# Attention 2's maxima product in 64x64 tiles, sums and FFN bias in fours, third FFN scale apart, two normalisations on GpSimd, new orders

## The chip, the cores and the metric

The kernel runs as one program on the 8 NeuronCores of one Trainium2 chip. Each core takes 8 of the 64 batch entries, and no core speaks to another. The metric is the device time in microseconds (us) of the slowest core, the median of several executions.

Five instruction streams run on a core: PE (TensorE, matmuls; its weight loads are shown as PEld), DVE (VectorE), ACT (ScalarE), POOL (GpSimd) and SP (SyncE, which here only issues DMAs). Each executes its own queue in the order in which it was written, and waits on semaphores that the others increment. An instruction that waits holds up everything behind it in its queue.

## The reference

The input `x` is 64 x 64 x 256. Four residual layers follow, each with a LayerNorm (no affine part) in front and a tanh gate behind:

```
x = x + tanh(g_xattn[0]) * attention1(layernorm(x), ctx, ctx)      # 32 query heads, 8 key heads, head size 8
x = x + tanh(g_ffn[0])   * bitffn(layernorm(x), ...)               # 256 -> 2 x 1024 -> 256
x = x + tanh(g_xattn[1]) * attention2(layernorm(x), ctx, ...)      # 16 heads, latent keys of 64, RoPE
x = x + tanh(g_ffn[1])   * experts(layernorm(x), ...)              # 8 experts of 176, the best 2

def bit_linear(x, w, b):
    scale_x = 127.0 / clip(max(abs(x), axis=-1), 1e-05)
    x_dq = clip(round(x * scale_x), -128, 127) / scale_x
    gamma_w = clip(mean(abs(w)), 1e-05)
    w_dq = clip(round(w / gamma_w), -1, 1) * gamma_w
    return x_dq @ w_dq.T + b
bitffn(x) = bit_linear(silu(bit_linear(x, gate_w, gate_b)) * bit_linear(x, val_w, val_b), out_w, out_b)
```

Both attentions are a softmax over 64 keys; attention 2's scores come from products of small matrices (`Wq`, `w_kc_q`, `W_qr`, `W_kr`), which depend on the weights alone.

## The kernel before, in words

A core's 512 rows are 4 tiles of 128 rows (two batch entries each), `t` = 0 to 3; most buffers are double (`p` = t % 2). The kernel is a set of small step functions. Every engine has one `in_order` table: to each step it gives the positions, one for each tile, at which the step stands in that engine's queue. These five tables are the order of the work, written out by hand; nothing plans it at run time. All waits are in the steps themselves.

The stages, with the lines that matter:

- **Normalisation.** DVE computes the moments (L191, L197, L201), POOL the factor `rs` and the shift `sh` (`rstd`, L212 and L214), and ACT writes `x * rs + sh`, 128 x 256 (`normalise`, L229). This is so for all four layers (`ln1` to `ln4`).
- **Attention 1.** `a_qhigh` (DVE L1650) and `a_qnlow` (POOL L559) split the queries, `a_trans` (PE L1117) transposes them, `a_qevac` (ACT L847, DVE L1674) takes them out of PSUM. `tile_keys` (L392) builds the keys, on DVE for tiles 0 and 1. `a_pass1` (PE L1133) makes scores only for their maxima, `a_max` (DVE L1664) reduces them, `a_maxT` (PE L1147) transposes the maxima, `a_nmax` (ACT L823) writes them beside the queries, `a_scores` (PE L1159) makes the scores again less the maxima, `a_exps` (ACT L833) exponentiates, `a_weighted` (PE L1176) forms the weighted sums. It is four steps a tile, each with two pairs of heads: its weights are 128 x 32, one for each 32-column part of the array, so a step fills two of the four parts. `a_oevac`, `a_outT`, `a_final` finish the tile.
- **Filling matmuls.** `keep_warm` (PE L1056) is a 512-column product on zeros, 26 of them, all in the first third.
- **Folding the weights of attention 2.** `u_product`, `v_product`, `a_product`, `b_product` (PE L1069, L1077, L1088, L1098) with their evacuations on ACT and DVE, four groups, spread over attention 1 and the FFN.
- **FFN.** `absolute_sum` (ACT L774, once for each of the three weights), `scale_sums` (PE L1050, all three sums in one product), `scales` (DVE), `ternary_round` (DVE L1598, 128 x 2048), `ternary_out` (ACT L782). For each tile `f_xmax`, `f_xround`, `f_trans`, then `f_prod(j)` (PE) for each half `j` of 512 columns: two bias matmuls of 32 rows (L1225) into the gate's and the value's bank, then four 128x128 matmuls of 512 columns (L1229). `f_silu` (ACT L868), `f_value` (DVE L1730), `f_hscale` (DVE L1740), `f_round` (POOL L599), `f_htrans`, `f_outp` (PE L1256), `f_final` (DVE L1754).
- **Attention 2.** As attention 1: `l_query` (PE L1291), `l_pass1` (L1309), `l_max` (DVE L1776, 16 numbers a row), `l_maxT` (PE L1323, the 16 columns transposed), `l_nmax` (ACT L913), `l_scores`: 24 matmuls of 64x64 tiles (L1340), then the maxima product, 8 matmuls of 128x128 (L1344) with the 0/1 matrix `sel1`. Then `l_sums` (L1357), `l_recips` (L1372), `l_weighted` (L1392), `l_outp` (L1404). On POOL `l_keys`, `l_values`, `l_plow`, `l_clow`.
- **Experts.** `e_hid` (L1463), `e_spread` (L1484), `e_outp` (L1506) on PE, with the routing on DVE (`e_route`) and POOL (`e_comb`).

## Time and profile before

| | |
|---|---|
| time before | 152.42 us, median of 3 runs (151.85 to 152.54) |
| the profiled execution | 151.29 us; span of its slowest core 149.5 us, of the others 147.5 to 149.5 us |
| busy on the slowest core | PE 133.9, DVE 119.5, ACT 113.1, POOL 91.3 us |
| granted TensorE clock | 1.000 on seven cores, 0.999 on one |
| DMA | 17.84 MB, nearly all of it in the first 53 us |

The profile is of one execution on its slowest core (core 2). Busy time of PE contains the latency of its pipelined matmuls: a run of n matmuls costs the distance from its first start to the next instruction's start, and not the sum of the durations shown. "Idle before" names the engine whose work ended a wait.

### The profile page before, as it was taken

The numbers are of one execution on the slowest core, as the hardware profiler recorded it, in microseconds if no ns is written. First come the engines' busy times: TensorE is split into PE (matmuls) and PEld (weight loads), VectorE is DVE, ScalarE is ACT, GpSimd is POOL, SyncE is SP. The second block draws the span as 40 slices with busy tenths as digits, with TensorE's granted clock in tenths as the row PEclk, the third lists the DMA queues.
The fourth block names the chain that finished last, engine by engine and source line by source line (L and its number), as shares of the span: only waits on it lengthen the run. The fifth ranks groups of instructions, "written<-read, shape, count | busy, mean of one in ns | idle before, by whom it ended". The sixth has DMA issues, their size and how long they took to land.

```text
span 149.5 us, 5005 instructions; the slowest of 8 cores (147.5 to 149.5 us)
## 1 busy us (share of the span) xinstructions
PE 133.9 (90%) x1960; PEld 101.0 (68%) x1964; DVE 119.5 (80%) x278; ACT 113.1 (76%) x218; POOL 91.3 (61%) x161
## 2 busy tenths in 40 slices
PE   0679798999998899997998999979899999999992
PEld 0235345664543473766987788858799999999981
DVE  5676958999989999989976868798999985694521
ACT  3446899899997978675679989877899957572920
POOL 3514194895997275595856528578808568476660
PEclk9999999999999999999999999999999999999999
DMA  5899998589999940000093700000000000000111
GB/s 95 194 290 344 296 261 298 171 206 305 298 253 224 393 169 0 4 0 7 9 371 98 298 4 4 4 0 4 2 4 0 4 2 4 24 18 0 35 39 35
DMA packets 6807, 17.84 MB, mean 119 GB/s; under 512 B 1832, under 2 KB 3368, under 8 KB 6016
## 3 DMA queue, kind: packets, MB, share of 16 engines
q1 hardware_dynamic: 6784, 17.52, 39.0%
q8 instruction: 16, 0.26, 0.8%
q14 instruction: 7, 0.06, 0.2%
HBM read 16.99 MB, written 0.52 MB: 117 GB/s over the span
## 4 chain that ended last, share of the span: by engine, by line
PE 61%; DVE 12%; ACT 9%; issue 6%; POOL 4%; DMA 4%; SPq 1%; DVEq 0%; POOLq 0%; ACTq 0%
PE bank L1463 10%; PE bank L1506 10%; PE bank L1404 7%; PE bank L1229 4%; PE bank L1291 4%; DMA xs<-in_x 4%; ACT arena L833 2%; DVE arena L1664 2%; PE bank L1392 2%; PE bank L1340 2%; PE bank L1069 2%; PE bank L1056 2%; PE bank L1484 2%; DVE arena L1598 2%; PE bank L1225 1%
## 5 line engine op out<-in xcount | busy, mean ns | idle before, releaser
L1463 PE MATMUL bank<-arena,w1T 128*128 128x128 f16 x264 | 16.6, 219 | 0.6 <-DVE arena L1802 0.6
L212 POOL TENSOR_TENSOR arena<-arena,half 128x1 f32<-128x1 f32 x16 | 9.2, 575 | 12.7 <-DVE arena L201 12.7
L1463 PEld LDWEIGHTS bank<-arena,w1T 128*128 128x128 f16 x264 | 15.1, 98 | 0.7 <-issue 0.7
L1506 PE MATMUL bank<-w2T,arena 128*128 128x256 f16 x132 | 15.4, 272 | 0.0
L1056 PE MATMUL bank<-wA 128*128 128x512 f16 x26 | 10.9, 494 | 5.0 <-DVE wA L1568 5.0
L708 POOL TENSOR_TENSOR arena<-arena 128x512 f16<-128x512 f32 (+1 forms) x12 | 12.0, 1016 | 5.3 <-ACT arena L992 5.1
L980 ACT ACTIVATE arena<-bank,late 128x128 f32<-128x128 f32 x44 | 12.6, 381 | 2.9 <-PE bank L1463 2.9
L724 POOL TENSOR_TENSOR arena<-arena 128x512 f16<-128x512 f32 x8 | 9.7, 1225 | 7.9 <-ACT arena L926 7.9
L1664 DVE TENSOR_REDUCE arena<-bank 128x8 f32<-128x512 f32 x16 | 10.9, 684 | 3.7 <-PE bank L1133 3.6
L1506 PEld LDWEIGHTS bank<-w2T,arena 128*128 128x128 f16 x132 | 12.8, 98 | 1.4
L229 ACT ACTIVATE arena<-xs,arena 128x256 f32<-128x256 f32 x16 | 9.6, 598 | 4.7 <-POOL arena L214 4.7
L1291 PE MATMUL bank<-arena,wA 128*128 128x128 f16 x192 | 12.4, 220 | 0.8 <-issue 0.8
L1291 PEld LDWEIGHTS bank<-arena,wA 128*128 128x128 f16 x192 | 11.3, 98 | 1.4 <-issue 1.2
L1404 PE MATMUL bank<-wB,arena 128*128 128x256 f16 x96 | 11.3, 273 | 0.0
L1879 DVE SCALAR_TENSOR_TENSOR arena<-arena,bank 128x512 f32<-128x512 f32 (+1 forms) x12 | 7.5, 640 | 3.6 <-PE bank L1484 3.5
L992 ACT ACTIVATE arena<-arena 128x512 f16<-128x512 f32 (+1 forms) x12 | 7.0, 605 | 4.2 <-DVE arena L1879 4.2
L1404 PEld LDWEIGHTS bank<-wB,arena 128*128 128x128 f16 x96 | 9.3, 98 | 1.0
L716 POOL TENSOR_TENSOR arena<-arena 128x512 f16<-128x512 f32 x8 | 8.6, 1090 | 1.3 <-ACT arena L944 1.2
L833 ACT ACTIVATE arena<-bank 128x512 f32<-128x512 f32 x16 | 9.1, 606 | 0.0
L1229 PE MATMUL bank<-wgv,arena 128*128 128x512 bf16 x28 | 7.4, 381 | 0.5 <-issue 0.3
L599 POOL TENSOR_SCALAR arena<-arena 128x1024 f32<-128x1024 f32 x4 | 5.0, 1244 | 4.6 <-DVE arena L1744 4.5
L1133 PE MATMUL bank<-arena 128*128 128x256 f16 x32 | 6.5, 292 | 1.5 <-DVE arena L392 0.9
(213 smaller groups left out, 378.2 us busy)
## 6 DMA issues: line engine op xcount, KB each, us to landing
arena<-in_w SPq DMA_DIRECT2D x3, 1024.0 KB, 12.3
arena<-in_Wq SPq DMA_DIRECT2D x3, 512.0 KB, 12.4
arena<-in_Wo SPq DMA_DIRECT2D x3, 512.0 KB, 13.7
arena<-in_w1T SPq DMA_DIRECT2D x1, 1408.0 KB, 6.9
arena<-in_w2T SPq DMA_DIRECT2D x1, 1408.0 KB, 6.7
halves<-in_halves SPq DMA_DIRECT2D x1, 1280.0 KB, 11.3
arena<-in_Cq SPq DMA_DIRECT2D x3, 384.0 KB, 12.5
arena<-in_Dq SPq DMA_DIRECT2D x3, 192.0 KB, 12.3
```

What stands on the lines that cost most here:

```text
L229: a.activation(dst, src, ACT.Identity, scale=ln.rs[:, p, :], bias=ln.sh[:, p, :]).then_inc(ln.xn, 1)
L708: g.tensor_tensor(hs[:, p, 1, part], hf[:, p, part], hs[:, p, 0, part], ALU.subtract).then_inc(e_hs, 1)
L724: g.tensor_tensor(PT3[:, p, 1, b], PTf[:, b], PT3[:, p, 0, b], ALU.subtract).then_inc(l_pl, 1)
L833: a.activation(PT1[:, p, j], bank[4 + j % 2][:, :], ACT.Exp, scale=8.0 ** -0.5 / (S_Q * S_K)).then_inc(a_exp, 1)
L980: last = a.activation(sh4[:, p, j * P:(j + 1) * P], bank[HID4[(p + c) % 2]][:, (j - j0) * P:(j - j0 + 1) * P], ACT.Silu, bias=b1c[:, j:j + ...
L1056: pe.matmul(bank[2][:, :], warm[:, 0:P], warm, start=True, stop=True)
L1229: last = pe.matmul(into[k][:, :], xqT[:, p, c, :], wgv[:, c, cols], start=False, stop=(c == 1))
L1291: last = pe.matmul(bank[QUERY3[2 * t + j]][:, k * P:(k + 1) * P], wA[:, wp, c, pair * P:(pair + 1) * P], xT3[:, p, xp, c, :], start=(n == ...
L1404: last = pe.matmul(bank[5][:, 0:D], cT[:, p, cp, k, :], wB[:, wp, k, :], start=(k == 0 and n == 0), stop=(k == PAIRS1 - 1 and n == 2))
L1463: last = pe.matmul(bank[HID4[(p + c) % 2]][:, (j - j0) * P:(j - j0 + 1) * P], w1T[:, wp, k, j * P:(j + 1) * P], xT4[:, p, xp, k, :], start ...
L1506: last = pe.matmul(bank[OUT4[t]][:, 0:D], hs[:, p, hp, j * P:(j + 1) * P], w2T[:, wp, j, :], start=False, stop=(j == EB - 1 and n == 2))
L1664: v.tensor_reduce(mx1[:, p, gp, 8 * b:8 * b + 8], bank[MAX1[j % 2 if t < 2 else 0]][:, :].rearrange("p (k n) -> p k n", k=8), AX.X, ALU.ma ...
```

## The change

What is changed:

- `normalise` of layers 1 and 2 is a POOL `tensor_scalar` (multiply, add, two per-row operands) in place of an ACT activation. Layers 3 and 4 stay on ACT.
- `a_weighted(j)`, four steps of two matmuls (two head pairs), becomes `a_weighted(b)`, two steps of four, which waits for two exponentials at once.
- `f_prod(0)` issues the bias matmuls of both halves, four, one for each 32-row part of the array; it therefore waits until both halves' gate and value banks are free. `f_prod(1)` has no bias matmul and no wait of its own.
- `scale_sums` handles the first two weights; the third has a product and a scale of its own (`out_scale_sum`, `out_scale`).
- Attention 2's maxima stand 128 columns wide (64 per row half), so that the maxima product is 16 matmuls of 64x64 tiles. `l_maxT` transposes 128 columns, `l_nmax` writes 128 rows; the zeros that `l_zero` writes go to `mx3`.
- `idb` moves from the load `halves` to the load `late`, `sel1` is half as large, and `halves` is loaded near the end of SP's queue.
- All five `in_order` tables are new.

```diff
@@ normalise
-                a.activation(dst, src, ACT.Identity, scale=ln.rs[:, p, :], bias=ln.sh[:, p, :]).then_inc(ln.xn, 1)
+                if ln is ln1 or ln is ln2:
+                    a.tensor_scalar(dst, src, ln.rs[:, p, :], ln.sh[:, p, :], ALU.mult, ALU.add).then_inc(ln.xn, 1)
+                else:
+                    a.activation(dst, src, ACT.Identity, scale=ln.rs[:, p, :], bias=ln.sh[:, p, :]).then_inc(ln.xn, 1)
@@ SP's order
-                (weights_in, (6, 8, 9)),
-                (head_query, (10, 14, 20, 21)),
-                (head_out, (11, 17, 22, 23)),
-                (halves_in, (18,)),
+                (weights_in, (7, 9, 10)),
+                (head_query, (8, 16, 18, 23)),
+                (head_out, (11, 17, 20, 21)),
+                (halves_in, (22,)),
@@ POOL's order, the part up to the FFN
-                (rstd(g, ln1), (2, 3, 5, 11)),
-                (a_qnlow, (4, 8, 13)),
-                (a_keys_late, (9, 16)),
-                (bias_scale, (20,)),
-                (router_weights, (49,)),
-                (rstd(g, ln2), (17, 23, 32, 36)),
-                (b2_scale, (22,)),
-                (l_keys, (29, 27, 31)),
+                (rstd(g, ln1), (2, 4, 7, 15)),
+                (normalise(g, ln1, a_qh), (3, 5, 9, 16)),
+                (a_qnlow, (8, 11, 19)),
+                (a_keys_late, (14, 21)),
+                (bias_scale, (24,)),
+                (router_weights, (59,)),
+                (rstd(g, ln2), (22, 27, 34, 39)),
+                (normalise(g, ln2, f_tr), (23, 29, 35, 41)),
+                (b2_scale, (57,)),
+                (l_keys, (42, 36, 44)),
@@ ACT's order
-                (normalise(a, ln1, a_qh), (0, 3, 9, 17)),
-                (absolute_sum, (7, 13, 20)),
-                (a_nmax, (8, 15, 24, 37)),
-                (a_oevac, (16, 26, 40, 47)),
-                (ternary_out, (31, 34, 46)),
-                (normalise(a, ln2, f_tr), (27, 38, 55, 62)),
-                (wb_high, (33, 49, 65, 77)),
-                (f_silu(0), (50, 56, 63, 71)),
+                (absolute_sum, (10, 13, 23)),
+                (a_nmax, (5, 12, 19, 30)),
+                (a_oevac, (11, 21, 31, 41)),
+                (ternary_out, (26, 38, 46)),
+                (wb_high, (28, 43, 56, 71)),
+                (f_silu(0), (42, 48, 54, 63)),
@@ PE
+            def out_scale_sum():
+
+                pe.wait_ge(q_abs, 3)
+                pe.wait_ge(a_nm, TILES)
+                pe.matmul(bank[3][:, 2 * P:2 * P + 1], ones_sum[:, :], wabs[:, 2:3], start=True, stop=True).then_inc(q_sum, 1)
@@ a_weighted
-            def a_weighted(j):
-                    for c in range(2):
-                        pair = 2 * (j % 2) + c
+            def a_weighted(b):
+                    pe.wait_ge(a_exp, 4 * t + 2 * b + 2)
+                    for pair in range(4):
@@ f_prod
-                        pe.wait_ge(f_sil, 2 * t + j - 1)
-                        pe.wait_ge(f_h, 2 * t + j - 1)
-                    for k in range(2):
-                        rows = slice(64 * k + 32 * j, 64 * k + 32 * j + 32)
-                        pe.matmul(into[k][:, :], rqT[rows, p], bgv[rows, :], start=True, stop=False)
+                    if j == 0:
+                        pe.wait_ge(f_xe, t + 1)
+                        if t:
+                            pe.wait_ge(f_sil, 2 * t)
+                            pe.wait_ge(f_h, 2 * t)
+                        for k in range(2):
+                            for i, to in enumerate((GATE2, VAL2)[k]):
+                                rows = slice(64 * k + 32 * i, 64 * k + 32 * i + 32)
+                                pe.matmul(bank[to][:, :], rqT[rows, p], bgv[rows, :], start=True, stop=False)
@@ l_maxT, l_scores, l_nmax
-                pe.transpose(bank[3][0:16, 0:P], mx3[:, p], idf).then_inc(l_mt, 1)
+                pe.transpose(bank[3][:, 0:P], mx3[:, p], idf).then_inc(l_mt, 1)
-                for r in range(2):
-                    for k in range(4):
-                        last = pe.matmul(bank[SCORE3[r]][:, k * P:(k + 1) * P], sel1[:, r, k, :], nm3[:, p], start=False, stop=(k == 3))
-                    last.then_inc(l_s, 1)
+                for k in range(4):
+                    for r in range(2):
+                        rows = slice(64 * r, 64 * r + 64)
+                        for c in range(2):
+                            last = pe.matmul(bank[SCORE3[r]][64 * c:64 * c + 64, k * P:(k + 1) * P], sel1[rows, k, 64 * c:64 * c + 64],
+                                             nm3[rows, p], start=False, stop=(k == 3))
+                        if k == 3:
+                            last.then_inc(l_s, 1)
-                a.activation(nm3[0:16, p], bank[3][0:16, 0:P], ACT.Copy, scale=-1.0, bias=S_P * S_L * S_K).then_inc(l_nm, 1)
+                a.activation(nm3[:, p], bank[3][:, 0:P], ACT.Copy, scale=-1.0, bias=S_P * S_L * S_K).then_inc(l_nm, 1)
@@ PE's order, in parts
-                (keep_warm, (0, 1, 2, 3, 4, 6, 7, 9, 11, 13, 14, 15, 17, 18, 19, 23, 27, 29, 31, 34, 36, 40, 41, 47, 51, 54)),
-                (a_trans, (5, 12, 35, 58)),
-                (a_maxT, (22, 39, 61, 79)),
-                (b_product, (74, 94, 108, 120)),
-                (f_prod(0), (96, 100, 107, 113)),
-                (f_prod(1), (97, 101, 109, 117)),
+                (keep_warm, (0, 1, 2, 3, 4, 5, 6, 7, 9, 10, 11, 12, 13, 15, 17, 18, 20, 23, 24, 26, 29, 35, 36, 43, 44, 45)),
+                (a_trans, (8, 22, 38, 52)),
+                (a_maxT, (25, 41, 58, 73)),
+                (b_product, (70, 89, 102, 115)),
+                (f_prod(0), (87, 93, 99, 107)),
+                (f_prod(1), (91, 94, 103, 110)),
@@ DVE's order, in parts
-                (init_warm, (6,)),
-                (a_keys_high, (12, 16)),
-                (a_max(0), (15, 21, 31, 43)),
-                (a_max(1), (17, 25, 32, 45)),
-                (a_max(2), (19, 27, 34, 48)),
-                (a_max(3), (20, 29, 38, 53)),
-                (wb_low, (50, 73, 93, 111)),
-                (f_value(0), (74, 82, 92, 101)),
+                (init_warm, (2,)),
+                (a_keys_high, (12, 20)),
+                (a_max(0), (16, 23, 31, 43)),
+                (a_max(1), (17, 27, 32, 46)),
+                (a_max(2), (18, 28, 34, 50)),
+                (a_max(3), (19, 29, 36, 52)),
+                (out_scale, (61,)),
+                (wb_low, (53, 74, 97, 114)),
+                (f_value(0), (73, 84, 93, 105)),
```

## Rows read from the trace of the kernel before

**Rows 1.** Stretches: length; PE, PEld, DVE, ACT, POOL busy; clock; DMA share, GB/s.
```profile
15.75:46.04 30.29, 27.84 (x359) 16.02 (x360) 27.13 (x62) 29.06 (x45) 21.95 (x32) 1.00 0.92 260
46.04:67.30 21.26, 20.23 (x274) 12.51 (x279) 20.01 (x51) 16.46 (x32) 13.97 (x30) 1.00 0.39 125
67.30:79.00 11.70, 10.54 (x157) 8.98 (x153) 10.07 (x24) 7.81 (x14) 7.63 (x14) 1.00 0.34 125
79.00:105.00 26.00, 24.53 (x531) 20.73 (x532) 21.31 (x38) 22.39 (x40) 16.84 (x19) 1.00 0.17 59
105.00:146.90 41.90, 41.24 (x606) 38.21 (x604) 29.89 (x79) 29.73 (x80) 25.12 (x51) 1.00 0.04 12
```

**Rows 2.** The chain that ended last, its start: start us, us, what.
```profile
9.90 0.58 PE bank L1133 x2
10.48 0.43 PE bank L1056
...
15.75 0.40 PE bank L1147 x2
```

**Rows 3.** Timeline of the head: start us, us, engine line op, idle before.
```profile
11.13 1.22 DVE L392 TENSOR_TENSOR arena<-keys,early 128x1024 f16<-128x1024 f16 x1
14.14 0.69 DVE L1664 TENSOR_REDUCE arena<-bank 128x8 f32<-128x512 f32 x1 [1.13 <-PE bank L1133]
```

**Rows 4.** Groups by line, ACT: busy us, mean ns, idle before.
```profile
L229 ACT ACTIVATE arena<-xs,arena 128x256 f32<-128x256 f32 x16 | 9.6, 598 | 4.7 <-POOL arena L214 4.7
L774 ACT ACTIVATE wgv<-arena 128x2048 bf16<-128x2048 f32 x2 | 3.8, 1902 | 0.0
```

**Rows 5.** POOL's scalings and a DVE instruction beside two of them (timeline).
```profile
4.90 0.27 POOL L214 TENSOR_SCALAR arena<-arena 128x1 f32<-128x1 f32 x1
71.40 1.12 POOL L599 TENSOR_SCALAR arena<-arena 128x1024 f32<-128x1024 f32 x1 [0.82 <-DVE arena L1744]
28.74 1.28 DVE L1598 TENSOR_SCALAR arena<-arena,rgam 128x2048 f32<-128x2048 f32 x1
28.96 1.19 POOL L214 TENSOR_SCALAR arena<-arena 128x1 f32<-128x1 f32 x1
30.75 2.61 POOL L538 TENSOR_SCALAR brow<-brow,rcol 128x512 f32<-128x512 f32 x1
```

**Rows 6.** Timeline of PE: two joined `a_weighted` and the next step.
```profile
28.50 0.64 PE L1176 MATMUL bank<-arena 128*32 128x256 f32 x8
29.07 0.71 PE L1077 MATMUL bank<-arena 128*128 128x128 f32 x4
```

**Rows 7.** The chain, further on: a single `a_weighted`, and a `b_product`.
```profile
35.54 0.56 PE bank L1176 x4
...
57.57 1.01 PE bank L1098 x8
```

**Rows 8.** Timeline of PE: bias matmuls and what follows them.
```profile
47.33 0.39 PE L1225 MATMUL bank<-bgv,arena 32*128 32x512 bf16 x2
47.65 1.04 PE L1229 MATMUL bank<-wgv,arena 128*128 128x512 bf16 x4
```

**Rows 9.** Timeline of DVE: the FFN's first two values.
```profile
49.14 1.41 DVE L1730 SCALAR_TENSOR_TENSOR arena<-bank,arena 128x512 f32<-128x512 f32 x2
```

**Rows 10.** Timeline of POOL: the router's weights begin and end.
```profile
73.72 0.20 POOL L618 TENSOR_TENSOR gb<-late 128x8 f32<-128x8 f32 x1
74.69 1.27 POOL L678 TENSOR_TENSOR arena<-arena 128x512 f32<-128x512 f32 x1
```

**Rows 11.** Timeline of PE in attention 2.
```profile
79.02 0.86 PE L1340 MATMUL bank<-arena,kbd 64*64 64x256 f16 x24 [0.38 <-ACT arena L913]
79.81 0.62 PE L1344 MATMUL bank<-arena,halves 128*128 128x128 bf16 x8
80.27 1.55 PE L1291 MATMUL bank<-arena,wA 128*128 128x128 f16 x24
91.62 0.42 PE L1357 MATMUL bank<-arena,halves 128*32 128x64 f16 x32
```

399 lines of the change are left out of this document (200 added, 199 removed).

## The prediction

> **What bounds the kernel now.** I read the busy times first, then the chain of waits, then the stretches of the span, and last the timelines around each edit. The granted TensorE clock is 1.00 in every stretch [rows 1], so no stretch is explained by a throttle that the profile records.
>
> I cut the span at five events of PE's queue: 15.75 (the first transposition of maxima, `a_maxT` of tile 0 [rows 2]), 46.04 (the first bias matmul of the FFN), 67.30 (shortly before attention 2's first query product), 79.00 (its first score product [rows 11]) and 105.00 (the experts begin). From 15.75 to 46.04, 30.29 us, ACT is busy for 29.06, DVE for 27.13, PE for 27.84 and POOL for 21.95 [rows 1]. ACT is the tightest, DVE has 3.16 us of idle time, and POOL 8.34. PE's number contains filling matmuls. From 46.04 to 67.30 PE has 1.03 us idle and DVE 1.25: two engines bound it together, while ACT has 4.80 idle. From 67.30 to 79.00 PE still lacks 1.16 us. From 79.00 on PE bounds: 24.53 of 26.00 and 41.24 of 41.90 [rows 1]. So relief of ACT is worth something before 46, relief of PE is worth its full price only after 79, and in the FFN relief of one engine is worth little without the other.
>
> **The change part by part.** All durations are from the profiled execution, whose own time is 151.29 us (span 149.5 and 1.79 around it). The median of the runs is 152.42, 1.13 above it. I take the difference that the change makes from the trace and set it against the median.
>
> *The head.* The chain has the first pass for maxima at 9.90 and the transposition of the first tile's maxima at 15.75 [rows 2], so 5.85 us for four passes and four reductions. DVE put a key product of 1.22 us between the first and the second reduction, and waited 1.13 us for PE before a third [rows 3]. The new order has the four reductions of tile 0 side by side and that key product behind them. Four reductions of 0.69 are 2.76 us. Against it, 13 filling matmuls stand ahead of the first pass, where there were 7. At the 0.43 us that 512 columns take there [rows 2] (the 1.2 GHz level, 512 columns in 0.427) six more are 2.6 us. The zeros they read are written earlier (`init_warm` from position 6 to 2 of DVE's queue) and PE had slack there, so I charge 0.6. Then the first pass starts at 10.5. Three passes at 0.43 and four filling matmuls at 0.43 bring the end of the last pass to 13.95, and its reduction to 14.65: a gain of 1.1. If PE runs at 2.4 GHz by then, DVE decides: 9.9 + 0.2 + 2.76 = 12.9, a gain of 2.8. If all six filling matmuls delay the path, it loses 0.9. Twice as much filling early speaks for the faster level, so I take a little more than the slow reading, **-1.5**, with ends -2.8 and +0.9. The query transposition behind the filling matmuls moves with them, within this bound. SP's queue now has the first `head_query` load ahead of the second and third FFN weight. The absolute sums that read them come later in ACT's queue too (the first stands behind four exponentials), so I cost this at nothing. Without that cover, a late weight would hold ACT by at most the length of one sum, 1.90 [rows 4].
>
> *Normalisation on POOL, new order, 15.75 to 46.04.* Sixteen ACT normalisations take 0.598 us each [rows 4]. Two of layer 1 and two of layer 2 stood in this stretch: -2.4 on ACT. The first absolute sum now comes into it (+1.9), the third `ternary_out` (2048 columns like the sum, so about 1.9) and the second `wb_high` (128x512, about 0.6) now stand behind the first `f_silu`: ACT -3.0. DVE gains the key product (1.22), one reduction (0.69) and the third scale's two small instructions (about 0.3), and loses the second `wb_low` (about 0.7): +1.5. Its load is then 28.6 us against the 30.29 that the stretch took. The gain is at most 1.7, and I take half, since the idle time of a queue that waits on three others doesn't vanish: **-0.8**, ends -1.7 and 0.
>
> What POOL pays: one two-operand scaling of 128x1024 takes 1.12 and of 128x1 0.27 [rows 5], which makes 256 columns 0.27 + 0.85/4 = 0.48 us, less than ACT's 0.60. The other end is the bias scaling, 2.61 for 512 columns, of which 1.28 lie beside a DVE instruction [rows 5]: 1.3 to 1.5 for 256. The destination of layer 1 is written in runs of 8, which no row shows on POOL. I take 0.6. Six normalisations are then 3.6 us of the 8.34 that POOL has idle, and three steps (`b2_scale`, two of `l_keys`) have left the stretch. Behind a normalisation wait `a_qnlow`, the bias parts and `f_rparts`, and for these PE.
>
> *Weighted sums in fours.* Two joined steps cost 29.07 - 28.50 = 0.57 [rows 6], and a single one 0.56 [rows 7]: fours cost what twos cost. But of the eight pairs only one was split (by the last pass of tile 3), so 0.56 us of PE goes, once, in a stretch where PE is not the tightest. It is inside the -0.8.
>
> *What is put off.* The second `b_product`, 1.01 us [rows 7], the last `a_outT`, and `wb_low` stand behind the first `f_prod` now, in a stretch in which neither PE nor DVE has more than 1.3 us idle [rows 1]. I charge **+0.9**, ends 0 and +1.5. The third `ternary_out` falls into ACT's 4.80 us of idle time there; if that cover were gone, it would cost its 1.9.
>
> *FFN bias in fours.* Two bias matmuls cost 47.65 - 47.33 = 0.32 us [rows 8]; the second pair of each tile goes: 4 x 0.32 = 1.28 on PE. Since DVE bounds the stretch too, I take **-0.8**, ends -1.28 and 0. The new wait: `f_prod(0)` of tiles 1 to 3 needs both values of the tile before, so one `f_value` more, 0.7 each (1.41 for two [rows 9]). Behind it in PE's queue stand `v_product`, `f_outp` and the next transpositions. PE usually has a folding product ahead of it; **+0.4**, ends 0 and +2.1.
>
> *Handing over to attention 2.* The router's weights occupied POOL from 73.72 to 74.69, 0.97 us [rows 10], ahead of the last value sum and the third `rstd` of layer 3; they now stand behind both. PE misses 1.16 in this stretch, so **-0.5**, ends -1.0 and 0.
>
> *Maxima product.* Eight 128x128 matmuls cost 80.27 - 79.81 = 0.46 us [rows 11]. The sixteen new ones, by the 64x64 ones of 256 columns (0.79 for 24, 33 ns each), are 0.53. By the 128x32 ones of 64 columns (0.42 for 32, 13 ns each) they are 0.21. They have 128 columns, so I take the middle, 0.35: 4 x -0.11 = **-0.45**, ends -1.0 and +0.3. The wider transposition and the write on 128 rows have the same number of columns as before, so nothing. The Trainium skill, in "TensorE: Matmul & The Clock Gate", "Wait — 56ns, not 53.3ns?", says that two matmuls never start closer than about 25 ns. By that sixteen would take 0.40 and the four tiles save 0.24. The 13 ns of the row speak against it for matmuls in different parts of the array.
>
> *Other orders and loads.* `halves` is loaded behind a wait for the first `b_product`, but its first reader is now attention 2's score product at 79; `idb`, needed by the FFN, is in `late`. Nothing, as long as the load lands before 79; PE's whole queue stands behind it. The order after 79 is new in many places, and PE's idle time there, 1.47 + 0.66 [rows 1], could go or double: 0, ends -1 and +1.
>
> **Sum:** -1.5 - 0.8 + 0.9 - 0.8 + 0.4 - 0.5 - 0.45 = -2.75 us. Profiled time 148.5, median **149.7 us**.
>
> **The rivals.**
>
> *A: the gains add up.* If PE is fast early and the handovers close, the ends -2.2 (head), -1.5, +0.4, -1.2, +0.1, -0.9, -0.8 give -6.1: 146.3. For it: each is within its rows. Against: all at once, and ACT's idle waits are on others.
>
> *B: the FFN takes it back.* DVE's whole work hardly changes, and it has 1.25 us idle from 46.04 to 67.30. If DVE was the true bound from 15.75 to 67.30, the head's gain is spent as idle time at the handover, and only the maxima product (-0.45) and the router (-0.5) stay, with some waits on the new bank condition: about -0.5, 151.9. For it: DVE's 47.14 of 51.55 us. Against: 4.4 us idle is still more than the gain.
>
> *C: GpSimd is the wrong engine for it; slower.* A POOL scaling of 128x1 that takes 0.27 alone took 1.19 beside DVE's 128x2048 `ternary_round` [rows 5]: the two hold each other up. If a normalisation takes 1.4 us, as the bias scaling suggests, each is 0.8 over ACT's. In layer 1 it is on the way to `a_qhigh` for all four tiles and in layer 2 to `f_xmax`; about six of eight on the path are +4.8, and with -2.75 + 0.8 for a relief of ACT that then finds no taker, +2.8: 155.2. It decides from about 0.6 + 1.95/6 = 0.93 us for one normalisation. Against: the two-operand form took 1.12 for four times the columns [rows 5]. The Trainium skill, "GPSIMD Engine Reference", "Performance versus the Vector engine" and "Specifications", calls this engine the wrong choice for elementwise work and says that it shares its SBUF interfaces with VectorE; the 1.19 agrees with the second, the 1.12 does not with the first.
>
> *D: the change doesn't do what it says in one place:* the four bias matmuls don't run side by side and cost 0.64 for the four. Then -2.75 + 0.8 = -1.95, 150.5, inside the forecast's range.
>
> **Chances.** Forecast (with D) 0.58, its own range 148.2 to 151.3; A 0.15; B 0.15; C 0.12. A measurement of this kernel tells 0.5% (0.76 us) from no change: faster is below 151.66, slower above 153.18. Faster: the forecast's 0.56, all of A, 0.05 of B, 0.01 of C: 0.77. Same: 0.02 + 0.09 + 0.02 = 0.13. Slower: 0.01 of B and 0.09 of C: 0.10. The range for 8 in 10 reaches to A and to B: 146.9 to 152.7.
>
> **What would show it.** Right: the first transposition of maxima at about 14.3; the new POOL scaling at 0.48 to 0.7; the first FFN bias matmul near 44; four bias matmuls in 0.32 to 0.40; the maxima product at 0.35; no router step ahead of layer 3's `rstd`. Wrong: POOL scalings above 0.93, or DVE instructions stretched beside them; a first pass later than 10.5; a wait of PE for L1730 ahead of the bias matmuls longer than 0.4 in sum; the stretch from the first bias matmul to the first score product longer than 33.5 (32.96 before).

## The result, and the profile after

The new kernel takes 145.75 us (median of 4 runs, 145.63 to 146.12), the kernel before 152.16 (4 runs, 151.85 to 152.54). The ratio is 0.9594, 95% interval 0.9552 to 0.9636. The forecast was 149.7, and its range of 146.9 to 152.7 does not hold the result: the gain is 6.4 us where 2.75 were forecast.

The profiled execution took 145.68 us (151.29 before), a difference of 5.61. The other 0.8 of the 6.4 lies in the kernel before, whose profiled execution was 0.87 under the median of its four runs; the last section comes back to that. Its page, slowest core, busy time and share of each engine:

```profile
span 143.9 us, 5077 instructions; the slowest of 8 cores (141.9 to 143.9 us)
PE 130.2 (90%) x1998; PEld 99.5 (69%) x1998; DVE 120.4 (84%) x280; ACT 108.6 (75%) x210; POOL 96.6 (67%) x169
PEclk9999999999999999999999999999999999999999
```

The stretches of the same core, cut at the same events of TensorE's queue as in [rows 1], but for the middle cut, which is here the first query product itself (62.77). In the kernel before that product came at 68.94, 1.64 us behind the cut at 67.30, so the second and third rows compare with [rows 1] only in their sum. Columns as there:

```profile
12.93:40.63 27.70, 24.61 (x348) 14.55 (x348) 25.55 (x63) 26.80 (x41) 20.44 (x36) 1.00 1.03 284
40.63:62.77 22.14, 20.72 (x289) 13.34 (x290) 21.19 (x55) 18.56 (x34) 16.57 (x32) 1.00 0.47 151
62.77:73.61 10.84, 10.83 (x158) 9.11 (x155) 9.99 (x21) 7.71 (x15) 7.36 (x9) 1.00 0.37 117
73.61:99.72 26.11, 23.70 (x580) 20.20 (x581) 21.76 (x41) 21.96 (x40) 18.42 (x24) 1.00 0.18 66
99.72:141.29 41.57, 41.41 (x592) 38.09 (x592) 32.05 (x78) 29.71 (x80) 26.92 (x50) 1.00 0.04 12
```

What the reader is to see: from the first maxima transposition to the first FFN bias it is now 27.70 us, where [rows 1] has 30.29. The next two together are 32.98 (32.96 before) and the last two 67.68 (67.90 before).

A profile has eight cores, and the slowest one is not always the typical one. So I read the same events on every core. Medians of the eight, in us:

| | start to first maxima transposition | to first FFN bias | to first query product | to first score product | to the last tile's final step | where that step starts |
|---|---|---|---|---|---|---|
| before | 14.11 (13.52 to 15.75) | 30.28 | 22.91 | 10.07 | 68.14 | 145.5 |
| after | 12.91 (12.04 to 13.46) | 27.70 | 22.14 | 10.84 | 66.59 | 139.9 |
| difference | -1.20 | -2.58 | -0.77 | +0.77 | -1.55 | -5.6 |

On the slowest cores alone (core 2 before, core 4 after) it is -2.82, -2.59, 0.00 for the next two together, and -0.20. The first transposition of core 2 of the kernel before came 1.6 us behind the median core's, so its head flatters the change. It did not begin late: its first pass started at 9.90, that of core 0 at 10.11. But TensorE took 0.43 us for 512 columns there up to 13.69 (its 1.2 GHz level) and 0.21 to 0.23 on the seven other cores, from the second instruction of the pass on (the 2.4 GHz level), while the granted clock of 9.90 to 13.69 reads 1.00 on all eight. That second instruction, on core 2 and then on core 0:

```profile
10.28 0.63 PE L1056 MATMUL bank<-wA 128*128 128x512 f16 x1
```

```profile
10.34 0.38 PE L1056 MATMUL bank<-wA 128*128 128x512 f16 x1
```

Core 4 of the new kernel has a stall at 83 us, told of at the end, that hides a gain there.

Some readings from the timelines of the new kernel (start us, us, engine, line, operation, idle time before it and what ended it). First TensorE's in the head, which answers to [rows 2, 3]:

```profile
9.97 0.38 PE L1140 MATMUL bank<-arena 128*128 128x256 f16 x2
...
12.93 0.39 PE L1154 MATMUL bank<-early,arena 128*16 128x128 f32 x2
```

GpSimd's normalisation, which answers to [rows 4, 5], and VectorE's four reductions side by side:

```profile
5.22 0.55 POOL L230 TENSOR_SCALAR arena<-xs,arena 128x256 f32<-128x256 f32 x1
...
10.39 2.48 DVE L1680 TENSOR_REDUCE arena<-bank 128x8 f32<-128x512 f32 x4
```

The first bias matmuls, which answer to [rows 8]: four in 40.95 - 40.63 = 0.32 us, as long as two took.

```profile
40.63 0.40 PE L1231 MATMUL bank<-bgv,arena 32*128 32x512 bf16 x4 [0.70 <-ACT arena L862]
40.95 1.04 PE L1235 MATMUL bank<-wgv,arena 128*128 128x512 bf16 x4
```

The maxima product, which answers to [rows 11]: 88.52 - 88.19 = 0.33 us for sixteen, where eight took 0.46.

```profile
88.19 0.40 PE L1351 MATMUL bank<-arena,halves 64*64 64x128 bf16 x16
88.52 2.79 PE L1413 MATMUL bank<-wB,arena 128*128 128x256 f16 x24
```

### The profile page after: what moved, and what is told of

Read it like the earlier page. It is cut to its first block, busy times and chain, and to the rows that moved or that the text cites. A ratio compares the mean times of both kernels' runs of the same rounds, so it can differ in the third digit from the quotient of the medians.

```text
span 143.9 us, 5077 instructions; the slowest of 8 cores (141.9 to 143.9 us)
## 1 busy us (share of the span) xinstructions
PE 130.2 (90%) x1998; PEld 99.5 (69%) x1998; DVE 120.4 (84%) x280; ACT 108.6 (75%) x210; POOL 96.6 (67%) x169
## 4 chain that ended last, share of the span: by engine, by line
PE 70%; DVE 10%; ACT 6%; POOL 4%; issue 4%; DMA 3%; SPq 1%; DVEq 0%
PE bank L1470 10%; PE bank L1513 10%; PE bank L1296 8%; PE bank L1413 6%; PE bank L1235 4%; DMA early<-in_early 3%; PE bank L1105 3%; PE bank L1261 3%; PE bank L1140 2%; POOL arena L727 2%; PE bank L1076 2%; DVE arena L1614 2%; PE bank L1401 2%; PE bank L1491 2%; PE bank L1314 2%
## 5 line engine op out<-in xcount | busy, mean ns | idle before, releaser
L212 POOL TENSOR_TENSOR arena<-arena,half 128x1 f32<-128x1 f32 x16 | 10.0, 625 | 11.1 <-DVE arena L201 11.0
L711 POOL TENSOR_TENSOR arena<-arena 128x512 f16<-128x512 f32 (+1 forms) x12 | 13.2, 1106 | 2.5 <-ACT arena L995 2.3
L1063 PE MATMUL bank<-wA 128*128 128x512 f16 x26 | 9.4, 478 | 3.8 <-DVE wA L1574 3.8
L727 POOL TENSOR_TENSOR arena<-arena 128x512 f16<-128x512 f32 x8 | 10.3, 1301 | 3.5 <-ACT arena L929 3.4
L1680 DVE TENSOR_REDUCE arena<-bank 128x8 f32<-128x512 f32 x16 | 10.5, 685 | 1.5 <-PE bank L1140 1.4
L719 POOL TENSOR_TENSOR arena<-arena 128x512 f16<-128x512 f32 x8 | 8.6, 1090 | 2.4 <-ACT arena L947 2.4
L1235 PE MATMUL bank<-wgv,arena 128*128 128x512 bf16 x32 | 8.1, 381 | 0.0
L1063 PEld LDWEIGHTS bank<-wA 128*128 128x128 f16 x26 | 2.9, 120 | 6.4 <-DVE wA L1574 3.8
L1841 DVE SCALAR_TENSOR_TENSOR arena<-bank,arena 128x512 f32<-128x512 f32 x8 | 5.5, 687 | 2.2 <-ACT arena L938 2.2
```

What stands on the lines that cost most here:

```text
L212: g.tensor_tensor(ln.rs[:, p, :], ln.ve[:, p, :], half[:, :], ALU.pow).then_inc(ln.rstd, 1)
L711: g.tensor_tensor(hs[:, p, 1, part], hf[:, p, part], hs[:, p, 0, part], ALU.subtract).then_inc(e_hs, 1)
L727: g.tensor_tensor(PT3[:, p, 1, b], PTf[:, b], PT3[:, p, 0, b], ALU.subtract).then_inc(l_pl, 1)
L1063: pe.matmul(bank[2][:, :], warm[:, 0:P], warm, start=True, stop=True)
L1235: last = pe.matmul(into[k][:, :], xqT[:, p, c, :], wgv[:, c, cols], start=False, stop=(c == 1))
L1680: v.tensor_reduce(mx1[:, p, gp, 8 * b:8 * b + 8], bank[MAX1[j % 2 if t < 2 else 0]][:, :].rearrange("p (k n) -> p k n", k=8), AX.X, ALU.ma ...
```

## The experiments

All times below are medians of the runs, with the ratio to the kernel before timed beside them and its 95% interval. "Worse than the new kernel" is the difference to 145.75, two medians taken at different times; by the ratios it would be up to 0.8 us less or 0.4 more. For three small ones (1.3, 1.1 and 0.7 us) the intervals overlap that of the new kernel, and the price is read from the traces. "Legs" are the times between the four maxima transpositions of attention 1 and from the fourth to the first FFN bias, read on a core whose granted clock is 1.0 there (but 0.94 in the last column of the row with ScalarE's normalisations). This table is the core of what was found; every row is worked out from the start times of TensorE's instructions in that kernel's timeline.

| kernel | leg 1 | leg 2 | leg 3 | last leg | sum | to first query product |
|---|---|---|---|---|---|---|
| before | 5.08 | 7.35 | 9.18 | 8.67 | 30.28 | 22.91 |
| before, GpSimd normalises | 5.05 | 7.33 | 9.38 | 7.96 | 29.72 | 23.86 |
| before, new head | 6.98 | 8.59 | 9.37 | 8.48 | 33.42 | 22.91 |
| before, both | 5.97 | 8.15 | 9.46 | 8.85 | 32.43 | 23.22 |
| new, third scale joined | 5.89 | 8.00 | 8.49 | 7.13 | 29.51 | 21.57 |
| new, ScalarE normalises | 6.97 | 6.21 | 10.47 | 7.47 | 31.12 | 26.99 |
| new, put-off steps back | 5.88 | 5.92 | 8.75 | 11.30 | 31.85 | 21.27 |
| new, folding back alone | 5.88 | 5.92 | 8.75 | 10.54 | 31.09 | 21.54 |
| **new** | 5.88 | 5.92 | 8.75 | 7.15 | 27.70 | 22.14 |

### One part of the change alone, in the kernel before

GpSimd normalises layers 1 and 2, each step right behind its `rstd`:

```diff
-                a.activation(dst, src, ACT.Identity, scale=ln.rs[:, p, :], bias=ln.sh[:, p, :])
+                if ln is ln1 or ln is ln2:
+                    a.tensor_scalar(dst, src, ln.rs[:, p, :], ln.sh[:, p, :], ALU.mult, ALU.add)
 POOL
+  (normalise(g, ln1), behind each rstd(g, ln1)), (normalise(g, ln2), behind each rstd(g, ln2))
```

> The kernel before with one edit: the normalisations of layers 1 and 2 are POOL's, each right behind its rstd, and leave ACT's queue; all other orders as before. Theory 1 (relief of ACT is the gain, whatever the order): the first FFN bias matmul comes about 1.5 us earlier than 46.04 and the kernel is 1 to 2 us faster (about 150.7). Theory 2 (the gain is in the orders, and the move to POOL only pays inside them): within 0.5 us of the kernel before. Theory 3 (POOL is slow at it): slower by 1 us or more, with scalings of over 0.9 us.

Measured 153.33, ratio 1.0041 (0.9994 to 1.0088). The stretch to the first bias got 0.6 shorter and the next one 0.9 longer.

The new order of the head on VectorE and TensorE, with the absolute sums behind the exponentials:

```diff
 DVE
-  a_max(0) 0, a_keys_high 1, a_max(1..3) 0
+  a_max(0..3) 0, a_keys_high 1
 ACT
-  absolute_sum 0, a_nmax 0, a_exps(0..3) 0
+  a_nmax 0, a_exps(0..3) 0, absolute_sum 0, a_oevac 0
 PE
+  six more keep_warm ahead of a_pass1(0) 0
```

> The kernel before with the head's order of the changed kernel alone: DVE's first 31 steps, PE's steps up to the second transposition of maxima (13 filling matmuls ahead of the first pass), and the first two absolute sums of ACT behind the first tile's exponentials; everything behind it as before. The first transposition of maxima is then near 12.9 us, where it was 15.75. Theory 1 (the head's gain of 2.8 reaches the end): about 2.5 us faster, 149.7. Theory 2 (a queue further on that is full from 16 to 46 us takes it back): the first FFN bias matmul moves by less than 1 us and the time by less than 1 us.

Measured 153.18, ratio 1.0034 (0.9993 to 1.0075). The first maxima transposition came 0.7 earlier (13.43 in the median core), and 3.1 us were lost behind it, in all of the first three legs: in the old orders the new head is worth nothing. Which wait makes those legs longer was not traced.

The new products (sums and bias in fours, 64x64 tiles) in the orders of before:

```diff
-  PE: a_weighted(0), a_weighted(1), a_weighted(2), a_weighted(3)
+  PE: a_weighted(0) = the first two, a_weighted(1) = the last two, in the place of the later one
+  f_prod(0): all four bias matmuls; maxima product: 16 matmuls on 64x64
```

> The kernel before with the changed forms of the matmuls alone, in the old orders: weighted sums in fours, FFN bias in fours, the maxima product in 64x64 tiles. Normalisations stay on ACT, the three scales stay joined, the five orders are the old ones (only the zeroing for the maxima stands earlier on DVE). Theory 1 (my terms): -0.8 + 0.4 for the bias, -0.45 for the maxima product, about -0.9 us together, 151.3. Theory 2 (they save what PE saves, 1.28 + 0.45 + 0.56): -2.3 us. Theory 3 (they matter only inside the new order): within 0.4 us of the kernel before.

Measured 152.73, ratio 0.9996 (0.9934 to 1.0058). TensorE has less to do between first bias and first query product (20.28 us busy on core 1, 21.07 on core 2 of before), but the stretch stays at 22.90 in the median core, and the one from first query product on at 78.3 (78.2 before).

The first two together:

```diff
+  both edits above (normalisation on GpSimd, new head)
```

> The kernel before with two parts of the change at once: layers 1 and 2 normalised on GpSimd, and the new order of the head. Alone the first gave a stretch from first maxima transposition to first FFN bias of 29.7 (30.28 before) and the second 33.4, with the transposition itself 0.7 earlier. Theory additive: 32.8 to 32.9, median 153.8 to 154.4. Theory coupled (the new order was late only because ScalarE's normalisations stood in its queue): 29 to 30.5, with the earlier transposition kept, median 151 to 152.

Measured 152.48, ratio 1.0017 (0.9982 to 1.0052). In the stretch the two add up (33.06 in the median core, 31.4 to 34.6): normalising on GpSimd does not by itself make the early head worth something. The median time lies between what the two theories expected. So none of the three parts tried alone, nor the first two together, moves the median of the kernel before by more than 0.5% (the intervals reach to 0.9%).

### One part undone, in the new kernel

ScalarE normalises again, at the places of its queue where it did before:

```diff
-                if ln is ln1 or ln is ln2:
-                    a.tensor_scalar(dst, src, ln.rs[:, p, :], ln.sh[:, p, :], ALU.mult, ALU.add)
+                a.activation(dst, src, ACT.Identity, scale=ln.rs[:, p, :], bias=ln.sh[:, p, :])
```

> The changed kernel with the normalisations of layers 1 and 2 back on ACT, at the places relative to its neighbours that they had before, and taken out of POOL's queue. All else as changed (145.75). Theory 1 (ACT's relief is 0.8 us of the gain, as forecast): 146.5. Theory 2 (ACT is what bounds 16 to 41 us and the relief is worth nearly its whole 2.4 us): 148. Theory 3 (nothing): 145.8.

Measured 155.50, ratio 1.0220 (1.0125 to 1.0315): 9.8 us worse than the new kernel, slower even than the one before, and far beyond what any of the three theories expected. The legs grow, and TensorE's mean granted clock is down to 0.954 to 0.989 on every core. On core 0, one of the three least touched by that, first transposition to first query product takes 58.1 us instead of 49.8. The queues around were laid out for GpSimd, so this is the price of the old places in the new orders, and not of ScalarE in orders made for it.

The old order of the head:

```diff
 DVE
-  a_max(0..3) 0, a_keys_high 1
+  a_max(0) 0, a_keys_high 1, a_max(1..3) 0
 ACT
+  absolute_sum 0 ahead of a_nmax 0
```

> The changed kernel with the old order of the head on DVE (its first 31 steps) and PE (up to the second transposition of maxima, 7 filling matmuls ahead of the first pass), and the first absolute sum ahead of the first a_nmax. All else as changed (145.75). Theory 1 (the head's 2.8 us reach the end one for one): 148.5. Theory 2 (the full queues behind it absorb it): under 146.5. If the first transposition of maxima isn't back near 15.7, the head's gain is not in these orders.

Measured 153.00, ratio 1.0045 (1.0002 to 1.0087). The first transposition came at 19.7 instead of 12.9; what follows is in sum nearly as in the new kernel (27.98 and 22.15 against 27.70 and 22.14; leg 1 is 0.8 shorter, leg 2 1.1 longer). The 6.8 us is no price of the head's order: GpSimd's queue still has the third tile's `rstd` ahead of `a_qnlow`, and VectorE's old order gives it the input for that late. Two queues of different versions don't fit together. What it does show is that a start 6.8 us later passes to the end in full (7.25 us in the medians).

The third FFN scale taken together with the first two:

```diff
-                pe.wait_ge(q_abs, 2)
-                pe.matmul(bank[3][:, 2 * P:2 * P + 2], ones_sum[:, :], wabs[:, 0:2], start=True, stop=True)
+                pe.wait_ge(q_abs, 3)
+                pe.matmul(bank[3][:, 2 * P:2 * P + 3], ones_sum[:, :], wabs[:, :], start=True, stop=True)
-                (out_scale_sum and out_scale leave their queues)
 ACT
-                absolute_sum 2 behind a_exps(0) 2
+                absolute_sum 2 behind a_exps(1) 1
```

> The changed kernel with one product and one scale step for all three FFN weights, as before, and the third absolute sum moved up in ACT's queue behind the second exponential of tile 1, where it stood before. The first FFN bias matmul needs the rounded first two weights, and they now wait for the third sum, 1.9 us of ACT. Theory 1 (forecast: the separate scale only costs 0.3 us of DVE): 145.5 to 146. Theory 2 (the separate scale keeps 1.9 us of ACT out of the way of the first FFN product): 147.5.

Measured 148.10, ratio 0.9722 (0.9665 to 0.9778): 2.35 us worse than the new kernel. The timeline shows why. TensorE stands on the third absolute sum before it can form the scales, in the middle of the second tile (leg 2 is 8.00, where it is 5.92). The trace names no releaser ("issue"), but the product's new condition is that sum, and its read-out ends at 25.63, 0.1 us ahead of the product:

```profile
23.64 1.91 ACT L779 ACTIVATE wow<-arena 128x2048 bf16<-128x2048 f32 x1
25.73 0.35 PE L1051 MATMUL bank<-wabs,ones_sum 128*128 128x3 f32 x2 [1.84 <-issue]
```

On the two cores whose clock stays at 1.0 this costs 1.8 us of the stretch, of which 0.57 come back. On the other six a slice at a lower granted clock follows the wait, and they lose 1.0 to 1.3 more.

The 128x128 maxima product:

```diff
-   16 matmuls: bank[...][64 * c:64 * c + 64, ...], sel1[rows, k, 64 * c:64 * c + 64], nm3[rows, p]
+    8 matmuls: bank[SCORE3[r]][:, k * P:(k + 1) * P], sel1[:, r, k, :], nm3[:, p]
```

> The changed kernel with the maxima product in its old form, eight 128x128 matmuls a tile, the maxima 16 wide; orders as changed. Theory 1 (forecast, 0.11 us a tile): +0.45 us, 146.2. Theory 2 (the 25 ns floor between two starts): +0.24, 146.0. Theory 3 (13 ns a matmul, four at once): +1.0, 146.8. The distance from the first matmul of the product to the next step in the trace tells it directly: 0.46 against 0.35 or 0.40 or 0.21.

Measured 147.06, ratio 0.9644 (0.9594 to 0.9693): 1.3 us worse. From the first query product to the end it is 78.50 us on all cores (77.43 in the median of the new kernel), so 1.07. On two of its cores the stretch to the first bias is longer too (29.3 and 29.9). Against core 6 of the new kernel, the one without the stall that the last section tells of, it is 1.5 (76.96), about three times what the product itself costs more. The time is near what the third theory expected, its reason is not what the trace shows: the sixteen took 0.33 a tile, not 0.21.

Weighted sums and FFN bias in twos:

```diff
-  PE: a_weighted(0), a_weighted(1) of four pairs each; f_prod(0) with four bias matmuls
+  PE: a_weighted(0..3) of two pairs each; f_prod(0) and f_prod(1) with two bias matmuls each
```

> The changed kernel with weighted sums and FFN bias in twos again (each bias pair ahead of its half, with the old bank conditions), orders as changed. PE gets 4 x 0.32 = 1.28 us more in the FFN, and the split weighted steps stand side by side, so cost nothing. Theory 1 (forecast: -0.8 for the bias, +0.4 for its wait): +0.4, 146.2. Theory 2 (PE is the bound of the FFN): +1.3, 147.0. Theory 3 (DVE is): 145.7 or less, since the wait goes.

Measured 146.86, ratio 0.9617 (0.9573 to 0.9661): 1.1 us worse. The stretch to the first bias is the same (27.70), so the sums in fours bring nothing there; the one behind it is 23.30 instead of 22.14, as the second theory expected: 1.16 for the bias.

The steps that were put off, put back ahead of the first FFN product:

```diff
 ACT
-  wa_high 1, a_oevac 3, f_silu(0) 0, wb_high 1, f_silu(1) 0, f_xevac 1, ternary_out 2
+  wa_high 1, ternary_out 2, a_oevac 3, wb_high 1, f_silu(0) 0, f_silu(1) 0, f_xevac 1
 DVE
-  f_xscale 0, ..., out_scale, ..., f_xround 1, ternary_round 2, ..., f_value(0) 0, wb_low 1
+  out_scale, ternary_round 2, f_xscale 0, ..., wb_low 1, f_value(0) 0
 PE
-  a_weighted(1) 3, f_prod(0) 0, a_outT 3, b_product 1
+  a_weighted(1) 3, b_product 1, a_outT 3, f_prod(0) 0
```

> The changed kernel with the steps that it puts off behind the first FFN product put ahead of it again: the third ternary_out ahead of the last a_oevac, the second wb_high and wb_low ahead of the first silu and value, the second b_product and the last a_outT ahead of the first f_prod, the third ternary_round ahead of the first f_xscale with the third scale before it. Theory 1 (putting off gains in front what it costs behind, +0.9 in my forecast and so 0 net): within 0.7 us of 145.75. Theory 2 (ACT bounds the front, and the third ternary_out's 1.9 us there is paid in full, while behind it was hidden): +1.9 us or more, 147.7 or above.

Measured 150.72, ratio 0.9899 (0.9854 to 0.9943): 5.0 us worse, of which 3.3 are in the stretches of an undisturbed core; on four of the eight the mean granted clock is 0.988. The first three legs are the same to 0.01, and the last one is 11.30 instead of 7.15. The chain of waits of core 1, ahead of the first bias at 44.91 (start us, us, what):

```profile
41.78 2.00 ACT wow L787
43.78 0.50 ACT arena L846
44.27 0.04 issue
44.32 0.66 PE bank L1195 x4
```

It is the third `ternary_out`, and the same thing stood in the same place in the kernel before, whose chain has there:

```profile
43.02 1.89 ACT wow L782
44.91 0.50 ACT arena L841
45.41 0.04 issue
45.45 0.66 PE bank L1189 x4
46.10 0.32 PE bank L1225 x2
```

2 us of ScalarE for a matrix that TensorE first reads at 52.75 in the new kernel, 12 us behind its first bias, and then the evacuation that the last transposition and, behind it in TensorE's queue, the first bias waited for. Behind the bias the putting back returns 0.87 (21.27 against 22.14).

Of these steps, the folding alone:

```diff
 ACT
+  wb_high 1 ahead of f_silu(0) 0
 DVE
+  wb_low 1 ahead of f_value(0) 0
 PE
+  b_product 1 ahead of f_prod(0) 0
```

> The new kernel with only the folding steps put back ahead of the first FFN product (second group's last product on TensorE, its high half on ScalarE, its low half on VectorE). ScalarE's load ahead of the first bias grows by 0.60 us. Theory ScalarE alone: stretch 28.3 to 28.6. Theory queue: TensorE's product stands behind the low half on VectorE that ended at 42.87 in the new kernel, so the first bias cannot come before about 43.9 to 44.2, that is a stretch of 30.9 to 31.3 (+3.4), given back in part up to the first query product (22.14 to about 21.0); median about 147.8 to 148.3.

Measured 149.72, ratio 0.9881 (0.9827 to 0.9936): 4.0 us worse, 2.8 in the stretches of an undisturbed core. The stretch is 31.09 on an undisturbed core, as the queue theory had it (30.9 to 31.3), where a load of 0.60 us more on ScalarE would give 28.3 to 28.6. TensorE's wait, from the timeline of core 1:

```profile
43.52 1.08 PE L1105 MATMUL bank<-arena 128*64 128x256 f32 x8 [3.07 <-DVE wA L1637]
44.54 0.39 PE L1231 MATMUL bank<-bgv,arena 32*128 32x512 bf16 x4
```

So the folding alone makes 3.4 of the 4.15. What the third `ternary_out` costs alone was not run: the waits for it and for the folding lie in large part side by side.

### The early part of one kernel with the late part of the other

Every queue of the new kernel up to its first `f_prod`, `f_silu`, `f_value` and `f_xbias`, and the order of before behind; then the other way round:

```diff
+  m_early_new: queues of after up to the first FFN product, queues of before from there on
+  m_early_old: queues of before up to the first FFN product, queues of after from there on
```

> The changed kernel up to its first FFN product (PE up to f_prod(0) of tile 0, ACT up to its silu, DVE up to its value, POOL up to f_xbias of tile 0, SP whole), and behind it the steps that are left in the order of the kernel before, on all four engines. The forms of the matmuls are the new ones. Theory 1 (the runs so far: from the first FFN bias matmul to the end every kernel takes 99.4 to 101.8 us in the old or the new order, so the whole gain lies ahead of it): within 1 us of the changed kernel, 145.5 to 147. Theory 2 (the later orders carry a share of the gain, as my terms for the hand-over and the maxima product had it): 148 to 149.

Measured 153.46, ratio 1.0103 (1.0022 to 1.0185). Both theories expected far less. The early stretch is the new one (27.70), but behind it 28.3 us pass to the first query product in the median core (25.8 to 30.4). TensorE stands 2.9 us before the third group's first product, for the second folding group's low half, which the old order has behind work of the first FFN tile.

> The mirror image: up to the first FFN product the orders of the kernel before, with layer 1's normalisations and layer 2's first two on ACT and the three FFN scales joined; behind it the orders of the changed kernel, layer 2's last two normalisations on POOL. The forms of the matmuls are the new ones. Theory 1 (the whole gain lies ahead of the first FFN product): within 1 us of the kernel before, 151.3 to 153. Theory 2 (the later orders carry a share): 149.5 to 150.5.

Measured 149.90, ratio 0.9882 (0.9828 to 0.9936): the late orders with the new products give 1.2%, as the second theory expected: 1.95 us between bias and query product (20.96) and 1.05 behind it (77.15 against 78.20). The products alone, in the old orders, gave neither. Core 6 has a slice at a lower clock (0.989) and ends 2.4 us behind the next slowest, which hides part of it.

### Is it the load of an engine?

By now I believed that ScalarE's load fills the stretch to the first bias: it is busy 26.80 of 27.70, and 29.06 of 30.29 in [rows 1]. Three runs were made to break that.

The third absolute sum over a quarter of its columns:

```diff
-                a.activation(dst, wraw[:, k]..., ACT.Abs, accum_out=wabs[:, k:k + 1])
+                (k == 2) a.activation(wow[:, 0, :], wraw[:, k, 0:wow.shape[2]], ACT.Abs, accum_out=wabs[:, k:k + 1])
```

> The new kernel, its third matrix's absolute sum taken over 512 of its 2048 columns, so that one ScalarE operation of 1.92 us before the first FFN bias becomes one of about 0.5 us (part of the computation is left out: the third scale is then taken from a quarter of the matrix). The stretch from the first maxima transposition to the first FFN bias is 27.70 us on seven of eight cores of the new kernel, with ScalarE busy 26.80. Theory ScalarE (its load fills the stretch): 26.2 to 26.5, and the median 144.3 to 144.6. Rival VectorE (busy 25.55 there, it is what is left): within 0.3 of 27.70, median 145.5 to 146. Rival order (only the waits between the queues count): anything in between, near 27.0.

Measured 146.55, ratio 0.9672 (0.9611 to 0.9733); the slowest core has a lower clock at 83 to 88 us and ends 1 us behind the next. ScalarE is busy 25.39 instead of 26.80, and the stretch is 27.49 on all eight cores.

The first two ternary roundings over a quarter:

```diff
-                v.tensor_scalar(wraw[:, k], wraw[:, k], rgam[:, k:k + 1], BIG, ALU.mult, ALU.add)
+                v.tensor_scalar(wraw[:, k, 0:n], wraw[:, k, 0:n], rgam[:, k:k + 1], BIG, ALU.mult, ALU.add)   # n = 512 if k < 2
```

> The new kernel, its first two ternary roundings on VectorE over 512 of 2048 columns (part of the computation is left out), two operations of 1.28 us becoming about 0.35 each, so VectorE loses 1.8 us ahead of the first FFN bias and ScalarE nothing. Theory ScalarE: the stretch from the first maxima transposition to the first FFN bias shrinks by no more than 0.5 (27.2 to 27.7), median 145.3 to 145.9. Rival VectorE: 25.9 to 26.3, median about 144.1.

Measured 145.49, ratio 0.9580 (0.9534 to 0.9627). The two operations take 0.48 each instead of 1.28, yet VectorE's busy time in the stretch falls by 0.7 only, as more of the third rounding now falls into it (1.2 us of it instead of 0.45). The stretch is 27.70 (28.33 on one core). The relief shows behind it: the first query product comes 0.58 earlier after the bias (21.56 instead of 22.14).

Both at once:

```diff
+  both shortened operations above
```

> The new kernel with both cuts together: the third absolute sum over 512 of 2048 columns (ScalarE -1.4 us) and the first two ternary roundings over 512 of 2048 (VectorE -1.6 us); part of the computation is left out. Alone they moved the stretch from the first maxima transposition to the first FFN bias from 27.70 to 27.49 and to 27.70. Theory two chains (ScalarE's queue and VectorE's queue are each filled there, and the longer one ends the stretch): together 25.9 to 26.6. Rival third chain (TensorE's own products and their round trips, 24.4 us busy, set it): 27.3 or more.

Measured 145.02, ratio 0.9527 (0.9462 to 0.9592). The stretch is 27.35 on every core. The load theory falls, and so does the theory of two full queues, which expected 25.9 to 26.6. The stretch on core 1 of this kernel (us, TensorE, weight load, VectorE, ScalarE, GpSimd), to be read beside that of the new kernel's core 4 above:

```profile
13.02:40.37 27.35, 24.42 (x349) 14.64 (x349) 24.78 (x63) 25.41 (x41) 19.87 (x36) 1.00 1.03 294
```

ScalarE has 1.4 and VectorE 0.8 less to do, and the end moves by 0.35. (The stretch behind it is again 21.56, so 0.93 is gained up to the first query product.) What is left is read from the chain and was not tested. Up to 33.7 us it is in the main the way of one tile through three engines: maxima pass on TensorE, reduction on VectorE, transposition on TensorE, evacuation on ScalarE, scores, exponentials, sums. The chain of this kernel's core 1 shows such a turn:

```profile
24.89 0.33 PE bank L1157 x2
25.22 0.02 issue
25.25 1.02 ACT arena L831
26.27 0.05 issue
26.31 0.61 PE bank L1169 x4
26.93 0.23 PE bank L1143 x2
27.16 0.03 issue
27.21 0.04 issue
27.25 0.69 DVE arena L1684
```

From the last tile's transposition on, the chain stays in ScalarE's queue, and the second `ternary_out` is on it, ahead of the evacuations that the first bias waits for:

```profile
37.99 1.34 ACT wgv L790
39.32 0.45 issue
39.77 0.37 ACT arena L863
40.14 0.18 ACT arena L865
40.32 0.05 issue
40.37 0.40 PE bank L1234 x4
```

The operation that was shortened on ScalarE lies ahead of this piece, on the far side of a wait for TensorE. So the load of an engine over the whole stretch does not tell the price, but ScalarE's work in the last 6.7 us of it may still set the end.

The version that the load theory pointed to: the third sum, its scale and both its ternary steps behind the first FFN tiles.

```diff
 ACT
-  a_exps(0) 2, absolute_sum 2, a_exps(1) 2, ..., f_xevac 1, ternary_out 2, u_out 2, ..., v_out 2
+  a_exps(0) 2, a_exps(1) 2, ..., f_xevac 1, absolute_sum 2, u_out 2, ..., v_out 2, ternary_out 2
 PE
+  out_scale_sum (into bank 2, behind u_out 2) ahead of v_product 2, which waits for out_scale
 DVE
+  out_scale behind f_hscale 0, ternary_round 2 behind f_value(0) 1
```

> A version of the new kernel with the third matrix's absolute sum, its scale and its two ternary steps put behind the first two FFN tiles' inputs (sum in bank 2 between two folding products), so that 2.1 us of ScalarE work goes from ahead of the first FFN bias to behind it, where ScalarE was busy 18.56 of 22.14 us. Theory ScalarE: the first stretch 27.70 shrinks to 25.6 to 26.2; behind it the first output product comes 0.5 to 1.5 us later after the bias; sum -0.5 to -1.5, median 144.3 to 145.3. Rival VectorE or order: the first stretch stays within 0.5 of 27.7 and the sum is 0 to +1.5.

Measured 150.89, ratio 0.9944 (0.9909 to 0.9978): 5.1 us worse than the new kernel. The first stretch gains 0.2 (27.50), and the one to the first query product goes from 22.14 to 27.3, on cores whose mean granted clock is 0.977 to 0.989. TensorE's waits of core 0 in it (waited for: us in total, times, longest):

```profile
PE bank L1251 <- POOL arena L602: 3.1, 1, 3.1
PE bank L1076 <- issue: 0.8, 1, 0.8
```

L1251 is the transposition of the first hidden tile, and its input from GpSimd came late. Which of the moved steps held it up was not traced. No run here beats the new kernel with the whole computation done.

### Has GpSimd room?

Each of the eight normalisations done twice, the first time into a spare tile:

```diff
                 if ln is ln1 or ln is ln2:
+                    a.tensor_scalar(spare[:, ln.base + t, :], xs[:, t, :], ln.rs[:, p, :], ln.sh[:, p, :], ALU.mult, ALU.add)
                     a.tensor_scalar(dst, src, ln.rs[:, p, :], ln.sh[:, p, :], ALU.mult, ALU.add)
```

> The new kernel with each of the eight GpSimd normalisations done twice, the first time into a spare tile, so that one costs about 1.1 us where it costs 0.55; GpSimd's load ahead of the first FFN bias rises from 20.4 to about 22.9 of 27.7 us. Theory slack (GpSimd is on no chain that ends late there): 0 to +1.2 us, median 145.7 to 147. Rival GpSimd too slow (the price at which the change was held to be lost lay at 0.93 us for one): +6 us or more, median 151.7 or later.

Measured 146.44, ratio 0.9601 (0.9546 to 0.9656), 0.7 us over the new kernel's 145.75, though by the ratios (0.9594) the two are the same. The stretch to the first bias is unchanged at 27.70 with GpSimd busy 22.89, and 0.5 us is lost behind it (22.63).

## Why the prediction was wrong, point by point

**The head, -1.5 forecast.** -2.82 on the slowest cores, its end; -1.20 in the median core. The first pass came at 9.97 and not at 10.5, and the filling matmuls beside it follow at some 0.21 us, the faster of the two readings of the forecast, which gave 12.9; it is 12.93. The slow reading was that of one core of eight, core 2 of the kernel before, and the others had the fast one already; it was not seen, because only one core was read. That more filling early speaks for the faster level, the traces bear out: with the old head 7 of 40 cores took 0.42 us or more for 512 columns in the first passes (5 kernels), with the new head 1 of 120 (15 kernels). Why, no run isolates.

**The stretch to the first bias, -0.8 forecast, at most -1.7.** -2.59, and this is the step that failed. It was priced by load: VectorE would be at 28.6 us, so at most 1.7 could be gained, and half of it was taken. VectorE fell to 25.55, and the count of its load was wrong as well. No reduction came in (0.69 counted): twelve stand in the stretch in both kernels. Most of the third `ternary_round` left it, which was not counted (3.9 us of such work before, 3.0 after), and one `a_final` instruction that lasted 1.55 us in the kernel before is back at 0.48. But the method was wrong beyond that, since cutting 1.4 and 0.8 us of load moves the end by 0.35. The price stood in the chain of waits: the third `ternary_out`, counted only as 1.9 us of ScalarE's load, lay 1.89 us long on the chain straight ahead of the first bias. The last leg went from 8.67 to 7.15, which is -1.52; the other 1.06 is in the legs of the tiles (21.61 to 20.55).

**The separate third scale, costed at 0.3 us of VectorE's work.** Joined again, it costs 1.8 us of the stretch, 1.2 net on an undisturbed core and 2.35 in the median of the runs; what the split saves is more than the 1.06 that the legs of the tiles gained. The forecast looked at what the split adds (two small instructions, one matmul), and not at what the joined one waits for: a sum of 1.91 us ahead of it in ScalarE's queue, with TensorE's whole queue behind.

**What is put off, +0.9.** That is what these steps cost where they stand now: 0.87. What they free was left to the load above; it is 4.15 us of the stretch when all are put back in the new order.

**FFN bias in fours, -0.8, and its new wait, +0.4.** 1.16 us gained in the new kernel, with four matmuls in 0.32. No wait for `f_value` stands ahead of the bias in TensorE's list of waits; the +0.4 did not come. In the orders of before the same edit gives nothing, which agrees with the forecast's "two engines bound it together" but does not prove it.

**Handing over, -0.5.** The router's steps are behind the third `rstd`, and the 0.81 us for which TensorE stood ahead of the first query product are gone. The 10.84 from there to the first score product, where it took 10.08, is no price of it: the last `b_product`, 1.01 us, stood ahead of the first query product and now stands behind it. Kernel before:

```profile
67.05 1.08 PE L1098 MATMUL bank<-arena 128*64 128x256 f32 x8
68.94 1.54 PE L1291 MATMUL bank<-arena,wA 128*128 128x128 f16 x24 [0.81 <-issue]
```

New kernel:

```profile
62.77 1.54 PE L1296 MATMUL bank<-arena,wA 128*128 128x128 f16 x24
64.25 1.08 PE L1105 MATMUL bank<-arena 128*64 128x256 f32 x8
```

No releaser is named for the 0.81 and no run moves the router's steps alone, so this term is neither shown nor refuted. From first bias to first score product the forecast's four terms sum to 0.0, and the traces have 32.98 and 32.98. That the sum is right is luck in part: the terms in it were not measured one by one.

**Maxima product, -0.45.** 0.33 a tile against 0.46, so 4 x -0.13 = -0.52, close to the forecast. By the Trainium skill, "TensorE: Matmul & The Clock Gate", "Wait — 56ns, not 53.3ns?", sixteen would take 0.40; here they start 0.33 / 16 = 21 ns apart, under its 25, so for matmuls in different parts of the array the trace does not agree. Undoing it costs 1.07 to 1.5, two to three times its own time, but in the old orders it brings nothing (78.32 against 78.20).

**Orders from 79 on, 0.** With the product -1.55 in the median core (68.14 to 66.59), so about -1.0 without it, the end of its range; on the slowest core -0.20.

**The rivals.** A (the gains add up, 146.3) had the size, and its condition on the head held. It had the size by luck in part: it took 1.5 for the stretch, which gave 2.59, and 0.8 behind 79, where the slowest core gained 0.20. B falls: the FFN took nothing back. C falls: one normalisation takes 0.54 to 0.56, under ScalarE's 0.598 [rows 4], and its deciding point is wrong as well, since at double the length the kernel loses 0.7 us at most and not its whole gain. The Trainium skill, "GPSIMD Engine Reference", "Performance versus the Vector engine", keeps elementwise work on VectorE, where it measures half the time for an addition of two tensors. No run here gives the normalisation to VectorE, so the traces don't test that; they compare GpSimd with ScalarE, and in the new orders GpSimd's queue has the room that ScalarE's has not. D falls (0.32 for four).

**What stays open.** The legs tell where the time went, and three of its sources are shown by undoing them (the third `ternary_out` and the folding put off, the third scale, the bias in fours). Undone one at a time they cost more together than the whole gain, so these prices hold for the new orders and do not add up to it. Between "before, both" (32.4 to 33.1) and "new, third scale joined" (29.5) lie 3 to 3.5 us that come from the rest of the five orders and the put-off steps together; no run splits them. Nor is the head's order priced by itself in the new kernel, since its one run met another queue's order.

## What to carry to other kernels

Don't price a move between in-order queues by the busy time of a stretch, even where an engine is 97% busy; go along the chain of waits and ask of each long instruction on it whether what follows in its queue needs it. Of an instruction that waits for several inputs together, ask when the last of them is ready, and what it would gain to wait for the early ones alone. Judge one edit of such a set in the place where it will live, since here those tried in both were worth nothing in the old orders and 1 to 10 us in the new, and read all cores of a profile before taking its slowest as typical.

## What the runs showed of the hardware

**A wait can cost twice.** In several of these kernels some cores show a slice of lower granted clock and others none, with the same program. The putting back of the folding on core 0 and core 1, windows around the first bias (columns as in [rows 1]):

```profile
43.50:47.50 4.00, 4.00 (x22) 1.95 (x19) 0.03 (x1) 2.16 (x3) 2.59 (x5) 0.57 1.02 348
```

```profile
43.50:47.50 4.00, 3.85 (x27) 2.00 (x27) 1.20 (x4) 2.51 (x4) 2.85 (x5) 1.00 1.04 339
```

Both come out of a TensorE wait of 3.08 and 3.07 us. On core 0 the granted clock is then 0.57, most of the 4 us at the lower level (1.2 GHz), and four matmuls of 512 columns take 1.89 us where core 1 has 1.04. The stretch to the first query product is 22.94 there and 21.54 on core 1, so the fall costs 1.4 us on top of the wait. With the third scale joined, TensorE's wait is 1.84 us on core 1, where the clock stays at 1.00, and 1.86 on core 4, where it falls, as on five others. In their profiled executions neither the kernel before nor the new one has such a slice on any core, so part of what the undone versions lose is this, and not the edit. Other executions of the kernel before do have one: of the 83 timed beside the experiments, 38 had a core with a mean granted clock under 0.995, and their median is 153.05, against 151.88 for the other 45. The four of the new kernel have none. So about 6.1 us of the 6.4 (151.88 to 145.75) are there without it; this says nothing of why the kernel before has it and the new one, in four executions, has not.

**A stall with no releaser.** In the new kernel TensorE stands still inside one group of `l_weighted`, between its 22nd and 23rd matmul, waiting for nothing that the trace shows:

```profile
82.21 0.85 PE L1401 MATMUL bank<-arena,vbd 64*64 64x256 f16 x22
84.59 0.30 PE L1401 MATMUL bank<-arena,vbd 64*64 64x256 f16 x2 [1.53 <-issue]
```

It is 1.53 us on core 4, which it makes the slowest, 0.2 to 0.4 on six of the others, and absent on core 6. With the weighted sums in twos it is 0.3 to 1.4 us in the same place, and with the 128x128 product it is gone. It is gone on all eight cores with the third scale joined too, a version with the 64x64 tiles and one product fewer in TensorE's queue, so the form of the maxima product is not enough to make it. The kernel before has none. With the third sum shortened it is 1.54 us on core 2, where the granted clock of 83 to 88 us is then 0.78; behind the 1.53 of the new kernel's core 4 it stays at 1.00. Its cause was not tried.
